# Masked cross-attention, memory and expert layers: order of the maxima pass, table words, maxima rows and expert weights

**Profile.** One profiled execution on the slowest core, in us unless ns is written; L12 is line 12 of the kernel. 1 busy time (PEld: TensorE's weight loads), 2 busy tenths in 40 slices (PEclk: granted clock), 3 DMA queues, 4 the chain that ended last, 5 costly groups with the idle time before them and its releaser, 6 DMA issues.

```text
span 833.4 us, 25212 instructions
## 1 busy us (share of the span) xinstructions
PE 594.3 (71%) x7467; PEld 434.7 (52%) x7468; DVE 461.7 (55%) x1380; ACT 248.9 (30%) x619; POOL 308.7 (37%) x397
## 2 busy tenths in 40 slices
PE   2378676777647888999977594975976950788870
PEld 1166565666532333333356393773865940777760
DVE  5456566778576444312157858848659561333434
ACT  2444452222102433444411323313313220332320
POOL 5245545665644433444400030430332334333340
PEclk9688888999768999999999696966957955999995
DMA  3188775544623777322200000000000004687765
GB/s 100 20 246 231 205 200 130 105 101 109 138 63 101 206 202 209 78 62 58 60 3 1 0 5 1 4 28 0 4 28 2 10 27 123 198 271 230 255 206 155
DMA packets 78366, 86.96 MB, mean 104 GB/s; under 512 B 11449, under 2 KB 57081, under 8 KB 78297
## 3 DMA queue, kind: packets, MB, share of 16 engines
q1 hardware_dynamic: 56652, 55.92, 23.9%
q10 hardware_dynamic: 16908, 20.37, 7.6%
q0 software_dynamic: 4736, 9.79, 6.4%
HBM read 70.14 MB, written 15.90 MB: 103 GB/s over the span
## 4 chain that ended last, share of the span: by engine, by line
PE 45%; DMA 16%; DVE 16%; issue 10%; SPq 5%; POOLq 3%; POOL 2%; ACT 1%; DVEq 1%; ACTq 0%
PE bank L658 8%; PE bank L768 6%; DMA mk<-in_mask 6%; DMA w_s<-in_W 6%; PE bank L669 5%; PE bank L652 4%; PE bank L804 4%; PE bank L627 4%; PE bank L868 2%; POOLq L272 2%; PE bank L614 2%; DVE mx L1144 1%; PE bank L746 1%; PE bank L879 1%; POOL routed L548 1%
## 5 line engine op out<-in xcount | busy, mean ns | idle before, releaser
L512 POOL TENSOR_TENSOR q<-qT,head 128x512 f32<-128x512 f32 x138 | 146.0, 1060 | 129.4 <-PE bank L658 103.7
L971 ACT ACTIVATE pT<-bank 128x1024 f32<-128x1024 f32 x69 | 70.7, 1024 | 106.1 <-PE bank L658 106.1
L1144 DVE TENSOR_REDUCE mx<-bank 128x8 f32<-128x1024 f32 x69 | 84.2, 1221 | 19.4 <-PE bank L627 19.0
L627 PE MATMUL bank<-kv,q 64*128 64x128 f32 x1104 | 93.1, 316 | 0.0
L1200 DVE TENSOR_TENSOR state<-state,bank 128x256 f32 x69 | 29.1, 421 | 108.2 <-PE bank L669 106.6
L627 PEld LDWEIGHTS bank<-kv,q 64*128 64x128 f32 x1104 | 78.8, 216 | 10.0 <-issue 2.5
L614 PE MATMUL bank<-cw,wk 128*128 128x128 f32 x138 | 39.4, 373 | 61.7 <-DVE kv L1140 42.2
L658 PE MATMUL bank<-q,kb 64*128 64x512 f32 x276 | 79.8, 655 | 1.6 <-DMA kb<-kvd 0.8
L516 POOL DMA_DIRECT2D mk<-in_mask x69 | 39.8, 577 | 80.6 <-DVE kv L1140 50.7
L556 POOL TENSOR_TENSOR a1T<-eye,mdT 128x256 f32<-128x256 f32 x16 | 13.0, 814 | 151.4 <-DVE mdl L1357 151.4
L573 POOL DMA_INDIRECT pairs<-ys,dest x39 | 37.4, 959 | 76.6 <-DVE ys L1468 72.4
(11 more groups left out here) (318 smaller groups left out, 1138.7 us busy)
## 6 DMA issues: line engine op xcount, KB each, us to landing
hkB<-in_ctxT SPq DMA_DIRECT2D x32, 384.0 KB, 3.2
hkA<-in_ctxT SPq DMA_DIRECT2D x32, 352.5 KB, 4.3
w_s<-in_W ACTq DMA_DIRECT2D x39, 256.0 KB, 3.8
w_s<-in_W SPq DMA_DIRECT2D x39, 256.0 KB, 3.5
kvd<-kv ACTq DMA_DIRECT2D x69, 132.0 KB, 2.6
vb<-kvd SPq DMA_DIRECT2D x69, 68.0 KB, 1.9
cw<-in_ctxT SPq DMA_DIRECT2D x69, 64.0 KB, 2.3
mk<-in_mask POOLq DMA_DIRECT2D x69, 64.0 KB, 3.7
```

What stands on the lines that cost most here:

```text
L512: return pool.tensor_tensor(q8[s][:], qT[:, bass.ds(b * S, S)].unsqueeze(1).to_broadcast([P, PAIRS, S]), head8[:].unsqueeze(2).to_broadcas ...
L627: mm = pe.matmul(EB[s][:, half, p * P:p * P + P], q8[s][r, 2 * p:2 * p + 2, :], kv[s][r, 0:KW], start=True, stop=True)
L971: act.activation(pT[s][:].rearrange("k p n -> k (p n)"), EB[s].rearrange("k h n -> k (h n)"), ACT.Exp).then_inc(s_exp, 1)
L1144: dve.tensor_reduce(mx[s][:], EB[s].rearrange("p h (j k) -> p (h j) k", k=KW), AX.X, ALU.max, negate=True).then_inc(s_nb, 1)
```

**Old kernel.**

| | before |
|---|---|
| median of 3 runs | 833.22 us (829.49 to 838.59) |
| the profiled execution's own time | 834.92 us |
| its span | 833.4 us |
| busy: TensorE, VectorE, ScalarE, GpSimd | 594.3, 461.7, 248.9, 308.7 us |
| granted TensorE clock, mean | 0.849 |

**Task.**

```
B, S, D, SK, H = 32, 64, 128, 1601, 16          # every batch has its own number of valid keys
k, v, q = ctx @ Wk.T, ctx @ Wv.T, layernorm(x) @ Wq.T
energy = where(mask == 0, 1e-20, einsum('bhqd,bhkd->bhqk', q, k))
x = x + softmax(energy / sqrt(8)) @ v @ Wo.T + bo
x = x + memory(layernorm(x))                     # chunked delta-rule memory, chunks of 64
xs = layernorm(x)                                # 2048 tokens
w, sel = top_k(xs @ Wg, 2); w = softmax(w)       # 8 experts
x = x + sum_k w[k] * (relu(xs @ W1[sel] + b1[sel]) @ W2[sel] + b2[sel])
```

**Patch.**

1. Pass A on TensorE: within an item's step the energies of the preceding item are issued ahead of this item's key and value projections, not behind them.
2. The table holds plain int32 words, one per item, in four rows (slot, batch, window, start), and an engine reads three neighbouring words into three registers in one read, with no shifts and masks behind it.
3. The six maxima rows go from `mt` straight to `mall` (6 transfers, three each from ScalarE's and SyncE's queues), not through a DRAM scratch; TensorE waits once for all six.
4. Experts: SyncE issues the first four `W1` transfers before it waits for the routed rows; the eight blank transfers are issued by ScalarE, not by GpSimd behind its scatters, and ahead of ScalarE's exponential of the gate differences.

```diff
+        table = sb("table", [1, 4, ITEMS], I32)
+            mall = sb("mall", [P, 4 * B, KW], BF16, stack=st1)
...
-        def slots_of(eng, t, row=0):
-            word = eng.value_load(table[0:1, row, bass.ds(t, 1)], min_val=0, max_val=2 ** (R * SLOTBITS) - 1)
-            return [keep(eng, (word >> (SLOTBITS * k)) & (2 ** SLOTBITS - 1), B) for k in range(R)]
-        def batches_of(eng, t):
-            return [keep(eng, b - (b >> 5), B - 1) for k, b in enumerate(slots_of(eng, t))]
...
+        def fetch(eng, row, first, regs):
+            eng.reg_load(regs, table[0:1, row, bass.ds(first, R)])
+        def words(eng, row, first, top):
+            regs = fresh_registers(eng)
+            fetch(eng, row, first, regs)
+            return [held(reg, top) for reg in regs]
...
+        def turned_row(eng, t, half):
+            eng.dma_start(mall[3 * half + t:3 * half + t + 1, :, :], mt[:, t, half, :]).then_inc(s_mr, 16)
...
-            sp.wait_ge(s_mrd, 48)
             sp.wait_ge(s_init, R + 2)
-            for part, (lo, hi) in enumerate(((0, 4), (4, B))):
-                sp.dma_start(mall[0:6, lo:hi, :], mrd[lo:hi].rearrange("b h t j n -> (h t) b (j n)")).then_inc(s_mr[part], 16)
+            for t in range(3):
+                sp.wait_ge(s_split, t + 1)
+                turned_row(sp, t, 1)
...
-            sp.wait_ge(s_routed, 16 * (2 * TILES + E))
-            sp.wait_ge(g["tile_done"], 1)
+            for j in range(NW):
+                weights(j)
+            sp.wait_ge(s_routed, 16 * 2 * TILES)
+            sp.wait_ge(s_ends, 16 * E)
+            sp.wait_ge(g["tile_done"], 1)
             for j in range(NT + 2):
                 if j < NT:
                     rows(j)
-                if j >= 2:
+                if j >= NW + 2:
                     weights(j - 2)
...
             with pool.Fori(0, n - 1) as it:
-                bs, ks = batches_of(pool, it + 1), starts_of(pool, it + 1)
+                bs, ks = words(pool, BATCH_, R * it + R, B - 1), words(pool, START_, R * it + R, SK - KW)
...
-            pool.wait_ge(s_tiles, 1)
-            pool.wait_ge(s_fill, 16)
-            for e in range(E):
-                r = pool.value_load(end_t[0:1, e:e + 1], min_val=0, max_val=E * SLOTS - P)
-                pool.dma_start(routed[bass.ds(r, P), :], blank[:]).then_inc(s_routed, 16)
...
             def trip_a(it, peeled=False):
                 for s in range(R):
-                    keys_values(R * it + s, s, 16 * it + 16, peeled and it == 0 and s == 0)
                     if not (peeled and it == 0 and s == 0):
                         energy(R * it + s - 1, (s + 2) % R, not (peeled and R * it + s - 1 < R))
+                    keys_values(R * it + s, s, 16 * it + 16, peeled and it == 0 and s == 0)
...
-            pe.wait_ge(s_mr[0], 16)
+            pe.wait_ge(s_mr, 96)
...
             act.wait_ge(g["total_psum"], 1)
+            act.wait_ge(s_tiles, 1)
+            act.wait_ge(s_fill, 16)
+            for e in range(E):
+                r = act.value_load(end_t[0:1, e:e + 1], min_val=0, max_val=E * SLOTS - P)
+                act.dma_start(routed[bass.ds(r, P), :], blank[:]).then_inc(s_ends, 16)
             act.activation(pw[:, 1, :], ldiff[:], ACT.Exp).then_inc(s_lexp, 1)
```

More of the change, by code:

```diff
@@ L47 @@
 ITEMS = B * WINDOWS + 4
-TRIPS = ITEMS // R
-SLOTBITS, WINBITS = 6, 4
 VC = 17
@@ L112, in build @@
         kvd = nc.dram_tensor("kvd", (ITEMS, P, KVC), F32, kind="Internal").ap()
-        mrd = nc.dram_tensor("mrd", (B, 2, 3, 4, KW), BF16, kind="Internal").ap()
         pairs = nc.dram_tensor("pairs", (2 * TOK + 6, D), F32, kind="Internal").ap()
@@ L140, in build @@
         pw = sb("pw", [P, 2, TILES])
-        table = sb("table", [1, 3, TRIPS], I32)
-        slotf = sb("slotf", [1, ITEMS])
-        packf = sb("packf", [1, 3, TRIPS])
+        table = sb("table", [1, 4, ITEMS], I32)
         npairs = sb("npairs", [1, 2], I32)
@@ L164, in build @@
                 xn0T = sb("xnrmT", [P, TOK], stack=st0)
-            mall = sb("mall", [P, B, 4 * KW], BF16, stack=st1)
+            mall = sb("mall", [P, 4 * B, KW], BF16, stack=st1)
             qT = sb("qT", [P, TOK], stack=st1)
@@ L231, in build @@
             "window_in", "wmask_in", "skipped_keys_in", "kv_stored", "kb_in", "vb_in"))
-        s_mr = [sem(f"mrow_in{s}") for s in range(2)]
+        s_mr = sem("max_rows_in")
         s_pool, s_wlv, s_wlp, s_var0, s_sd0, s_xn0, s_xn0T, s_xn0Ts, s_qp, s_qT, s_dcy, s_mskd, s_init = (sem(n) for n in (
@@ L237, in build @@
         s_tab = sem("table_ready")
+        s_ends = sem("ends_blanked")
         s_q8, s_k, s_v, s_E, s_kTm, s_vsb, s_nb, s_sumA = (sem(n) for n in (
             "qblocks", "k_psum", "v_psum", "energy_psum", "k_ready", "v_ready", "negmax", "headA_sum"))
-        s_nm, s_nmT, s_split, s_mrd, s_emx = (sem(n) for n in (
-            "max_all", "maxT_psum", "max_split", "max_rows_stored", "skip_exp"))
+        s_nm, s_nmT, s_split, s_emx = (sem(n) for n in ("max_all", "maxT_psum", "max_split", "skip_exp"))
         s_q8b, s_EB, s_exp, s_pv, s_add, s_sumB = (sem(n) for n in (
@@ L273, in keep, with fresh_registers @@
             return bass.RuntimeValue.of_register_unchecked(reg, min_val=0, max_val=top)
[L275 to L280, removed]
+        def fresh_registers(eng):
+            return [eng.alloc_register(f"word{next(fresh)}") for k in range(R)]
         def held(reg, top):
             return bass.RuntimeValue.of_register_unchecked(reg, min_val=0, max_val=top)
-        def slots_of(eng, t, row=0):
-            word = eng.value_load(table[0:1, row, bass.ds(t, 1)], min_val=0, max_val=2 ** (R * SLOTBITS) - 1)
-            return [keep(eng, (word >> (SLOTBITS * k)) & (2 ** SLOTBITS - 1), B) for k in range(R)]
-        def batches_of(eng, t):
-            return [keep(eng, b - (b >> 5), B - 1) for k, b in enumerate(slots_of(eng, t))]
[L292 to L298, removed]
+        def fetch(eng, row, first, regs):
[4 more added lines that the diff above has]
+            return [held(reg, top) for reg in regs]
+        SLOT_, BATCH_, WINDOW_, START_ = range(4)
         class Chain:
@@ L342, in windows @@
                 return [ctxT[bass.ds(b, 1), :, bass.ds(k0, KW)].rearrange("a p n -> p (a n)")
-                        for b, k0 in zip(batches_of(sp, t), starts_of(sp, t))]
+                        for b, k0 in zip(words(sp, BATCH_, R * t, B - 1), words(sp, START_, R * t, SK - KW))]
             def headA(i):
@@ L517, in mask_in @@
                     .then_inc(s_mk[s], 16)
-            firsts = batches_of(pool, 0)
-            for s, k0 in enumerate(starts_of(pool, 0)):
+            firsts = words(pool, BATCH_, 0, B - 1)
+            for s, k0 in enumerate(words(pool, START_, 0, SK - KW)):
                 mask_in(firsts[s], k0, s)
@@ L535, in _ @@
             with pool.Fori(0, n - 1) as it:
-                bs = batches_of(pool, it + 1)
+                bs = words(pool, BATCH_, R * it + R, B - 1)
                 for s in range(R):
@@ L651, in energyT @@
                 for half in range(2):
-                    pe.matmul(EB[s][:, half, :], onesb[:, half, :], mall[:, bass.ds(b, 1), :].rearrange("p a n -> p (a n)"),
+                    pe.matmul(EB[s][:, half, :], onesb[:, half, :], mall[:].rearrange("p (j b) n -> p j b n", b=B)[:, :, bass.ds(b, 1), :].rearrange("p j a n -> p j (a n)"),
                               start=True, stop=False)
@@ L671, in weighted @@
                 mm.then_inc(s_pv, 1)
-            batch_regs = carried(pe, "batch_next")
-            carry_on(pe, batch_regs, batches_of(pe, 0))
+            batch_regs = fresh_registers(pe)
+            fetch(pe, BATCH_, 0, batch_regs)
             def trip_b(it, first=False):
@@ L679, in trip_b @@
                     if s == R - 1:
-                        carry_on(pe, batch_regs, batches_of(pe, it + 1))
+                        fetch(pe, BATCH_, R * it + R, batch_regs)
                     if not (first and s == 0):
@@ L688, in _ @@
             trip_b(0, True)
-            pe.wait_ge(s_mr[1], 16)
-            pe.matmul(bank[7][0:1, 0:1], ones[0:1, 0:1], ones[0:1, 0:1], start=True, stop=True)
             with pe.Fori(1, n) as it:
@@ L925, in _ @@
             n = act.value_load(npairs[0:1, 0:1], min_val=SUMTRIPS + 2, max_val=B * WINDOWS // R + 1)
-            window_regs = carried(act, "window_next")
-            carry_on(act, window_regs, windows_of(act, 0))
+            window_regs = fresh_registers(act)
+            fetch(act, WINDOW_, 0, window_regs)
             def values(it, sums, first=False):
@@ L949, in values @@
                     if s == R - 1:
-                        carry_on(act, window_regs, windows_of(act, it + 1))
+                        fetch(act, WINDOW_, R * it + R, window_regs)
                     act.wait_ge(s_kTm, i + 1)
@@ L959, in _ @@
                 values(it, 0)
+            act.wait_ge(s_init, R + 2)
             for t in range(3):
                 act.wait_ge(s_split, t + 1)
```

(14 more changed lines are left out.)

**Effect.** Run time went down by 5.2%.

The changed kernel takes 789.18 us (median of 4, 786.91 to 793.39) beside 831.36 us before (median of 4, 829.25 to 838.59): a ratio of 0.9484, 95% interval 0.9411 to 0.9557. The span of its profiled execution is 791.8 us, 41.6 less than 833.4. Some executions of a kernel run a per cent or two slower at a lower granted clock, and the ratios and intervals here leave those out where the medians of all runs do not.

What follows compares the result with a forecast made beforehand. GpSimd was taken to pace pass A's trips, with VectorE the next bound and TensorE at nine tenths in pass B. Gains of 21 + 0 + 3 + 7 = 31 us off 833 gave 802 us, range 784 to 819.

Steps and rivals of the forecast that it cites:

- Pass A, forecast 21 us: Pass A, 23 trips of three items: 0.9 us saved per trip, 21 us in all, most of the change.
- GpSimd paces the trips: Pass A: 4.9 us of GpSimd work plus idle time makes 6.4 or 8.3 us, which sets each trip's length.
- idle times of 1.5 and 3.4 us: Pass A: GpSimd's idling ahead of a trip's first mask, read as table unpacking and code fetching.
- about 1 us off each seam: Pass A: ready-made table words should take about 1 us off GpSimd's stretch between trips.
- the next bound: Pass A: after GpSimd, VectorE limits next, nearly 2 us per item, about 6 to 6.5 us a trip.
- The order, forecast to hide more of the seam: Pass A: energies first release GpSimd's next block one item sooner, hiding more; counted within 0.9 us per trip.
- The danger that the forecast named: Pass A: keys wait for late query blocks, VectorE idles 1 us more per item; kernel near 845 us; slower 0.03.
- Maxima, forecast 0 to 1 us: Maxima: worth 0 to 1 us, since the second item's product waits for VectorE's memset of `state` and its chain.
- one hop saves 2 to 3 us of transfer: Maxima: sending the rows in one hop shortens their transfer by 2 to 3 us.
- Pass B, forecast 3 us: Pass B: TensorE runs at nine tenths; shorter seams on VectorE and TensorE give perhaps 3 us.
- Experts, forecast 7 to 8 us at the start: Experts: blanks on ScalarE and four weights already in; rows read near 697, product starts near 700, saving 7 to 8 us.

**Why the prediction was right, and where its steps were not.**

**Outcome.** 802 us was forecast, in a range of 784 to 819, and faster; measured were 789.18 us beside 831.36. Forecast was a gain of 31 us, and it was 42.

**The main cause** is the table in plain words: with the words alone the kernel took 805.19 us beside 830.24, a ratio of 0.9745, and so 25 of the 42 us; pass A fell from 201.5 to 180.2 us and pass B from 174.9 to 164.3. With the one hop and the experts' part added it took 798.15 us, 7 less, and with the new order on top 789.18, another 9. The words act through the register work of three sequencers. With GpSimd alone put back to packed words, pass A of the changed kernel went from 179.5 to 190.5 us. With SyncE put back in pass A (and VectorE in pass B), the first 36 items of pass A took 99.1 us in place of 91.6, and TensorE's waits for the windows that SyncE reads grew from 3.3 to 12.3 us there. With TensorE put back beside GpSimd and SyncE, pass B went from 164.3 to 173.5.

**Pass A, forecast 21 us, measured 22.1.** That GpSimd paces the trips was right for the later half, where its packed words cost 9.5 us (86.1 against 76.6 over items 36 to 69); in the first 36 items they cost 1.4 us and SyncE's, which the forecast left out, 7.5. That 22.1 lands so near 21 is in part chance: TensorE was busy for 145.8 us of pass A at a granted clock of 0.85 in the profile before, and for 138.0 at 0.90 after. The kernel with only the order changed, which takes as long as the kernel before (ratio 1.0004), had pass A at 193.5 us in a profile with a clock of 0.91, and the changed kernel's 179.5 is 14.0 less than that. Two parts of the reading of GpSimd were wrong. The idle times of 1.5 and 3.4 us ahead of a trip's first mask read were taken for unpacking and code fetching. The trace has one cause for both: each seam holds some 4.4 us of register work, and the idle time is short when the sequencer could start on it while the engine was still busy. In the trip whose mask read followed only 1.5 us of idle time, at 181.88, the loads for it stand at 177.7 and 179.1, beside mask reads and query blocks that went on until 180.4:

```profile
L286 POOLq TENSOR_LOAD <-table x1: 295/295/295, 177.7 to 177.7; - x1
...
L293 POOLq TENSOR_LOAD <-table x1: 292/292/292, 179.1 to 179.1; - x1
```

In the other, the last query block waited for energies, and nothing was read ahead. The Trainium skill, "Advanced Engine Details and Errata", section "Engine Queue Depths", gives GpSimd a queue of 8 instructions; a sequencer ahead of its engine agrees with that, though no run here shows the depth. Second, "about 1 us off each seam" came out right only in sum: from the last query block to the next mask read the seam fell by 1.6 us in the slow trips (4.4 to 2.8) and grew by 0.3 in the fast ones (179.32 to 181.88, 2.6 us). Nor was VectorE the next bound: in the last trips of pass A after, GpSimd works for 4.8 us and pauses for 1.8, which is the whole trip of 6.6, while VectorE is busy for 29.5 of the 39.8 us from the reduction of item 51 to that of item 69.

**The order, forecast to hide more of the seam.** A gain came only on top of the words. The danger that the forecast named, keys that wait for late query blocks, did not come, and its price of "up to 20 us or more" does not follow from its own 1 us per item, which over 69 items would be 69. With the order alone the ratio was 1.0004 (0.9957 to 1.0051). With the words in, undoing the order cost 9 us by the medians (798.15 against 789.18), and a trip took 7.4 us and not 6.6. With packed words a pair of trips takes 15.3 us with the old order and 15.1 with the new one, and GpSimd's idle times at its seams are the same in both, up to 3.4 us. The two effects were forecast as a sum, and they are more than one.

**Maxima, forecast 0 to 1 us, measured none** (8.1 and 8.2 us). The reason given was that VectorE's memset of `state` and the chain behind it gate the second item's product. They still do, and from the turning of the maxima to that product pass 18.9 us, 19.4 before:

```profile
219.37 7.10 DVE L1171 MEMSET state<- 128x8448 f32 x1 [1.71 <-issue]
...
233.79 1.01 PE L657 MATMUL bank<-pT,vb 128*32 128x128 f32 x16 [3.38 <-DVE state L1186]
```

But the step "one hop saves 2 to 3 us of transfer" failed: TensorE waits for the rows for 7.41 us where it waited 7.54. Each of the six transfers, 32 KB onto a single partition, lands 4.8 or 5.2 us after its issue by the medians (DMA issues after: KB each, median us to landing):

```profile
mall<-mt SPq DMA_DIRECT2D x3, 32.0 KB, 4.8
mall<-mt ACTq DMA_DIRECT2D x3, 32.0 KB, 5.2
```

TensorE also waits for more: for all six rows, 192 KB, where before its first wait was for the rows of the first four batches, 24 KB. What the shorter way and the larger amount each contributes was not separated.

**Pass B, forecast 3 us, measured 10.6.** This is the term that was mis-sized, and most of what the forecast lacked. The forecast took an engine that is busy nine tenths of the time for one with little to gain. Yet about half of the missing tenth was TensorE's own sequencer: with TensorE alone unpacking in pass B the stage took 9.2 us more, TensorE being busy only 1.2 us longer, and its idle time there was 16.6 us, 17.2 before and 8.7 in the changed kernel. With VectorE's packed words there the stage was 2.1 us longer, with GpSimd's 0.6.

**Experts, forecast 7 to 8 us at the start, measured 4.5, and 2.1 behind it.** The timeline after:

```profile
651.22 8.16 ACTq L1017 DMA_DIRECT2D routed<-blank  x8
...
655.95 3.96 SPq L402 DMA_DIRECT2D w_s<-in_W  x4
...
658.26 0.95 POOL L541 DMA_INDIRECT routed<-xs,slot_i  x1 [0.30 <-issue]
...
664.20 5.83 SPq L396 DMA_DIRECT2D xt<-routed  x6
```

The forecast had the rows read 12.5 us after the slot totals (697 against 684.5), and they are read 14.8 us after them (664.20 against 649.43); before it was 17.2 (701.72 against 684.52). Blanks no longer stand behind the scatters, but on ScalarE, where one is issued every 1.1 us against every 0.54 on GpSimd before, they last until 659.4, and the last scatter is issued until 659.2. The rows follow 5 us later; before they followed the last blank by 3.1 us (698.62 to 701.72). From the rows to the first up-projection pass 4.2 us, 6.2 before and 3 in the forecast. The first weight transfers, issued from 655.95 on, share the DMA engines with both, and that this lengthened the flight is likely but was not tried by itself. The Trainium skill, "Trainium Kernel Development and Optimization", section "Key Constraints", says that transfers from all queues run on the same 16 DMA engines; the transfers of this stretch come from three queues, and the trace does not contradict it. The first up-projection no longer waits for weights, as forecast.

**The start, not in the forecast: 2.7 us.** SyncE and GpSimd unpack before their first transfers too: with packed words put back on SyncE the start took 41.6 us, with them on GpSimd alone 38.2, where the changed kernel takes 35.5. Both of those include the packing on VectorE.

**What stays open.** With GpSimd and SyncE packed and the new order, pass A takes 190.5 us, and 201.5 before. TensorE is busy for 137.6 us of the one at a granted clock of 0.91 and for 145.8 of the other at 0.85, so 8.2 of the 11 us go with TensorE's busy time. Whether the lower clock made the trips longer or longer waits lowered the clock was not settled, nor what the order and VectorE's and ScalarE's register work add.

**What to carry to other kernels.**

Look at the sequencer's records between the iterations of a loop, not only at the engines' idle time: register work of a few us per trip can set the pace of an engine that looks half idle, and on an engine that is busy nine tenths of the time it was about half of the missing tenth. Cut a pass where its load changes before calling an engine's work free: SyncE's cost 0.6 us over the whole pass and 7.5 us in the half where it reads most. The seams here cost 1.5 us of idle time where the sequencer had started on them while its engine still had work, and 3.4 us where the engine had just waited. Where words are unpacked with shifts and masks, try one read of several registers, and test a reordering again after the seams are short: here it gave nothing before and about 9 us after.

**What the runs showed of the hardware that was not expected.**

A read of three words into registers took 0.74 to 0.95 us on GpSimd's sequencer and 0.77 on TensorE's; a read of one word took 0.30 us on both in the seams shown. Unpacking cost more: GpSimd's took 12 fused register operations of 46 to 281 ns and six single ones of 32 to 35 ns per trip, with gaps between them. Rows of 32 KB onto one partition landed after 4.8 to 5.2 us by the medians, while 64 KB windows over 128 partitions landed after 3.0 us in the same kernel.
